# Three PSUM banks instead of two for the attention scores of a transformer layer

### What does this kernel compute?

```python
xn = _layernorm(x, axis=-1)
x = x + attn(xn, Wq, bq, Wk, bk, Wv, bv, Wo, bo) + ffn(xn, W_router, ...)
# attn
local = (cols <= rows) & (diff <= 128)
glob = (rows < 1) | (cols < 1)
scores = einsum('bhqd,bhkd->bhqk', Q, K) * 64 ** -0.5
scores = where(local | glob, scores, -1e9)
out = einsum('bhqk,bhkd->bhqd', softmax(scores), V)
out = out.reshape(B, T, 1024) @ Wo.T + bo
# ffn: two experts with a hard top-1 choice, and one shared expert
y = (silu(xn @ Wg[e]) * (xn @ Wu[e])) @ Wd[e]
```

### Which lines change?

The score bank of head h is chosen from three banks, 0, 1 and 5, by h modulo 3; before it was bank 0 or 1 by h modulo 2. The partitions and the `exT` tiles stay as they were.

```diff
+    SBANKS = (0, 1, 5)
...
             for bi, (co, kt) in enumerate(blocks):
                 for h in (h0, h1):
-                    sb = h % 2
+                    sb = SBANKS[h % 3]
                     pbase = 64 * (h % 2)
...
             for h in (h0, h1):
-                sb = h % 2
+                sb = SBANKS[h % 3]
                 pbase = 64 * (h % 2)
...
             for h in (h0, h1):
-                sb = h % 2
+                sb = SBANKS[h % 3]
                 add("scalar", (lambda sb=sb, h=h, Wd_=Wd_: (lambda s: s.activation(
                     exT[h % 6][:, 0:Wd_], pb[sb][:, 0:Wd_], AF.Exp, scale=0.125)))(),
```

### What does the profiler show before the change?

One profiled execution on the slowest core, in us unless ns is written; L12 is line 12 of the kernel. 1 busy time (PEld: TensorE's weight loads), 2 busy tenths in 40 slices (PEclk: granted clock), 3 DMA queues, 4 the chain that ended last, 5 costly groups with the idle time before them and its releaser, 6 DMA issues.

```text
span 1757.9 us, 26940 instructions; the slowest of 8 cores (1750.2 to 1757.9 us)
## 1 busy us (share of the span) xinstructions
PE 1505.6 (86%) x8306; PEld 727.3 (41%) x8424; DVE 528.8 (30%) x1091; ACT 342.9 (20%) x643; POOL 196.1 (11%) x258
## 2 busy tenths in 40 slices
PE   3556697857788767999999999999999999999893
PEld 1233343325555532444444444444444444444341
DVE  1222012345555542100664110026622100333332
ACT  2443321125445510233000003310000133000000
POOL 1000000000000002111111111111122111110211
PEclk9967797955555569999999999999999999999997
DMA  6220303010000025357663223477456636762877
GB/s 101 84 72 13 48 1 49 14 24 19 19 14 19 19 46 102 57 55 79 74 59 49 81 75 43 42 85 85 43 67 73 71 37 70 80 68 44 156 148 132
DMA packets 150723, 106.31 MB, mean 60 GB/s; under 512 B 105652, under 2 KB 126262, under 8 KB 150582
## 3 DMA queue, kind: packets, MB, share of 16 engines
q0 software_dynamic: 133664, 75.72, 34.7%
q1 hardware_dynamic: 7702, 16.27, 3.0%
q10 hardware_dynamic: 9216, 12.59, 2.6%
HBM read 117.60 MB, written 33.29 MB: 86 GB/s over the span
## 4 chain that ended last, share of the span: by engine, by line
PE 75%; DMA 11%; ACT 5%; issue 5%; DVE 4%; POOL 0%; ACTq 0%; DVEq 0%; POOLq 0%; SPq 0%
PE pb L755 19%; PE pb L773 18%; PE pb L806 13%; PE pb L340 7%; DMA stx<-x 7%; PE pb L569 4%; PE pb L608 4%; PE pb L364 3%; DMA pscr<-sto 2%; PE pb L614 2%; ACT ovl L329 2%; PE pbT L325 2%; DVE sto L828 1%; ACT exT L587 1%; PE pb L710 1%
## 5 line engine op out<-in xcount | busy, mean ns | idle before, releaser
L806 PE MATMUL pb<-big 128*128 128x512 bf16 x1506 | 333.9, 381 | 9.1 <-DVE sto L828 7.5
L755 PE MATMUL pb<-xnT,stg 128*128 128x512 bf16 x1505 | 330.4, 379 | 2.0 <-ACT big L759 0.4
L773 PE MATMUL pb<-xnT,stg 128*128 128x512 bf16 x1505 | 330.4, 379 | 1.6
L777 DVE TENSOR_TENSOR big<-big,pb 128x512 bf16<-128x512 bf16 x192 | 132.0, 688 | 462.6 <-PE pb L773 462.4
L759 ACT ACTIVATE big<-pb 128x512 bf16<-128x512 f32 x192 | 114.6, 597 | 657.1 <-PE pb L755 656.9
L806 PEld LDWEIGHTS pb<-big 128*128 128x128 bf16 x1536 | 150.8, 98 | 191.7 <-issue 12.6
L755 PEld LDWEIGHTS pb<-xnT,stg 128*128 128x128 bf16 x1536 | 150.2, 98 | 181.8 <-issue 0.9
L773 PEld LDWEIGHTS pb<-xnT,stg 128*128 128x128 bf16 x1536 | 150.3, 98 | 181.2 <-issue 0.2
L587 ACT ACTIVATE exT<-pb 128x385 bf16<-128x385 f32 (+2 forms) x256 | 107.2, 473 | 131.4 <-PE pb L579 122.0
L340 PE MATMUL pb<-xnT,ovl 128*128 128x512 bf16 x498 | 119.1, 401 | 2.6 <-ACT ovl L329 1.2
L569 PE MATMUL pb<-big 64*128 64x128 bf16 x720 | 84.8, 293 | 32.8 <-ACT exT L587 24.5
(11 more groups left out here) (129 smaller groups left out, 855.9 us busy)
## 6 DMA issues: line engine op xcount, KB each, us to landing
out<-sto POOLq DMA_DIRECT2D x96, 256.0 KB, 4.4
stg<-Wg POOLq DMA_DIRECT2D x32, 256.0 KB, 4.8
stg<-Wu POOLq DMA_DIRECT2D x32, 256.0 KB, 5.2
big<-Wd POOLq DMA_DIRECT2D x4, 2048.0 KB, 19.9
stx<-x ACTq DMA_DIRECT2D x32, 256.0 KB, 3.4
stx<-x SPq DMA_DIRECT2D x8, 512.0 KB, 3.5
sto<-x SPq DMA_DIRECT2D x8, 512.0 KB, 3.5
pscr<-sto POOLq DMA_DIRECT2D x32, 128.0 KB, 2.6
```

The costliest lines, as they stand in the source:

```text
L755: add("tensor", (lambda f_=f_, ncs=ncs, td=td, bank=bank, sg=sg: (lambda t: t.matmul(pb[bank][:, 0:512], sg[:, 128 * td:128 * (td + 1)], x ...
L773: add("tensor", (lambda f_=f_, ncs=ncs, td=td, bank=bank, sg=sg: (lambda t: t.matmul(pb[bank][:, 0:512], sg[:, 128 * td:128 * (td + 1)], x ...
L777: add("vector", (lambda f_=f_, ncs=ncs, bank=bank: (lambda v: v.tensor_mul(big[:, H_OFF + T * f_ + 512 * ncs:H_OFF + T * f_ + 512 * (ncs + ...
L806: add("tensor", (lambda f_=f_, ntile=ntile, bk=bkv, woff=woff: (lambda t: t.matmul(pb[bk][:, 0:512], big[:, H_OFF + T * f_ + 128 * ntile:H ...
```

### What were the times without the change?

| what | value |
|---|---|
| time, lowest of the runs | 1763.49 us |
| profiled execution: time / span of its slowest core | 1759.47 / 1757.9 us |
| TensorE busy | 1505.6 us (86%) |
| ScalarE busy | 342.9 us (20%) |
| VectorE busy | 528.8 us (30%) |
| chain: TensorE / DMA / ScalarE / issue | 75% / 11% / 5% / 5% |
| score matmuls (L569): busy, count | 84.8 us, 720 |
| value matmuls (L608): busy, count | 86.6 us, 720 |
| exponentials (L587): busy, count, mean | 107.2 us, 256, 473 ns |
| masks (L598): busy, count | 77.5 us, 224 |
| attention loop, first to last score matmul | 381.3 to 629.1 us |

### Did it help?

The kernel now needs 2.1% less time.

The kernel takes 1727.97 us (median of 11 runs, against 1764.25 us in 10 runs of the kernel before). The ratio is 0.9793, with a 95% interval from 0.9771 to 0.9815; this ratio and all ratios and medians after it leave out runs in which the cores of one die were held at a lower clock, which the two medians here include. So the change saves about 2.1%; the interval does not settle whether it is more or less than 2%.

The account below looks back on a forecast made before the run. In the attention loop neither TensorE nor ScalarE is full; they wait for each other over two score banks. Savings of 1.4 and 0.8 us a block, 33 us over fifteen blocks plus about 1 us, take 1763 to 1729 us, range 1706 to 1745.

Parts of the forecast that it names:

- The step in the middle of a block: Attention loop, mid-block: the second head's score stall, say 0.36 us, goes four times, saving 1.4 us a block.
- The step at the head of a block: Attention loop, block head: half of two exponentials' 0.88 us goes, 0.44 us, nearly twice, saving 0.8 us a block.
- The sum: Whole attention loop: fifteen blocks give 33 us and the narrow last block about 1 us, from 1763 to 1729 us.
- the stages behind would start earlier by as much: Behind the attention loop: what follows starts earlier by as much as the loop saves.
- a slower end: Stage behind the loop: TensorE kept at half clock over two stretches adds some 47 us, so 1776 us.
- a faster one: Within the attention loop: a fuller stream could raise the clock, for about 1690 us.

### Why was the prediction right?

The main cause: before the change, the scores of a pair of heads could not be finished until both exponentials of the pair ahead had been read out of the two score banks, so scores and exponentials took turns; with a third bank the second head of a pair waits for one exponential less. The attention loop went from 247.8 to 215.2 us in the median of the cores, and within 0.1 us of that on each. That it is this wait is shown from two sides: two banks with another bank in place of bank 1 changed nothing (ratio 1.0007, 0.9998 to 1.0017), and the old two banks with exponentials cut to a third of their columns gave as large a gain without a third bank (loop 214.8 us).

The forecast was 1729 us in a range from 1706 to 1745 us; the kernel took 1727.97 us. That it is as near as 1 us is in part luck: the forecast counts down from 1763 us, while beside later runs the kernel before took 1760.05 and 1758.60 us and the changed one 1725.30 us. Of the outcomes by size, "within 2%" had the chance 0.53 and "faster by over 2%" 0.43; the interval of the ratio, 0.9771 to 0.9815, reaches into both. Point by point:

- The step in the middle of a block: a stall of about 0.36 us in four pairs, 1.4 us a block, would vanish. Right: a pair went from 1.63 to 1.29 us. With the third bank in the later pairs alone the loop fell by 20.8 us. That is 14 wide blocks of 1.39 us, 19.5 us, and 1.3 us from the two narrow ones.
- The step at the head of a block: half of the 0.88 us that two exponentials last, 0.44 us, nearly twice, 0.8 us a block. Right in the wait, a little large in the size: the step from the exponentials to the next scores went from 1.02 to 0.64 us, 0.38 us, twice. One exponential lasts 0.50 us and two last 0.88 us, so the second adds 0.38 us and not a half. With the third bank at the head alone the loop fell by 11.7 us.
- The sum: fifteen wide blocks at 2.2 us and a narrow one, 34 us. The loop gave 32.6 us. Slightly mis-sized: only 14 blocks are wide, and went from 16.20 us to 14.05 us (first score matmul of one to that of the next), 2.15 us each, 30.1 us; the first block gave 1.5 us and the last 1.0 us.
- That the stages behind would start earlier by as much: right. The feed-forward stage took 1004.6 us before and 1004.9 us after, so nothing was given back there.
- That the clock might fall in the stage behind (a slower end), or rise within the loop (a faster one): neither came. The granted clock was 0.50 throughout the loop in both kernels; in the 80 us behind it, it was 0.85 before and 0.88 after. The 1690 us of the faster end had no sum behind them.

What could have led astray is the idle time. The list of waits put down only 24.5 us of TensorE's idle time to the exponentials, in 32 waits, all at the heads of the blocks, and it fell only to 19.8 us (the waits of the score matmuls before and after: us in total, times, longest):

```profile
PE pb L569 <- ACT exT L587: 24.5, 32, 0.8
...
PE pb L570 <- ACT exT L588: 19.8, 32, 0.7
```

These rows alone account for 5 us of the 32.6 us. The stall in the middle stood mostly in the busy time: six score matmuls took 0.86 us before, of which 0.75 us were counted busy, and 0.50 us after. The chain, which cuts at each release, had it.

The Trainium skill says in "Perfetto Trace Analysis", section "Matmuls", that independent matmul groups should rotate through PSUM banks, so that the evacuation of one overlaps the matmuls of the next. The trace agrees: with three banks the exponentials run beside the value products and the next scores, and a middle pair takes 1.29 us instead of 1.63 us. The same page says in "Optimization Strategy" that a gap that repeats on the engine that should be saturated can mean that there is not enough SBUF or PSUM for the next tile. Here such gaps stood plainly at the heads of the blocks (32 waits, 0.8 us at most); in the middle of a block a gap of only 0.11 us was left of the stall of about 0.36 us, and no engine was named for it.

### What carries over to other kernels?

Two buffers shared in pairs by a consumer that takes them one after the other are not double buffering: producing the next pair waits for the end of the last one, and one more buffer is worth what the second consumer step adds per pair (here 0.38 us), up to the producer's own work. Compare how long the same group of instructions takes unstalled and in place; a wait behind the first instruction of a group can be counted as busy for the most part, and then no list of waits shows it. Count the groups of full size before multiplying: here 14 of the 16 blocks.

### What was not expected of the hardware?

With three banks TensorE was counted busy for all of a stretch of 9.80 us inside one block (566.0 to 575.8), and the granted clock stayed at 0.50, the lower level of 1.2 GHz, there as everywhere in the loop. In the 80 us behind the loop it was counted busy for only 58.19 us, mostly with 128x512 matmuls instead of 128x65 and 64x128 ones, and the clock was 0.88 on average. The Trainium skill says in "TensorE: Matmul & The Clock Gate", Part 1, that activity releases the throttle of the clock. By the busy time of these rows it did not in this loop; why is open, and no run tried it.
